# Interpolating a second sample column by matrix products in 10 of 49 sub-blocks, with moved biases and turned-hat copies, in a deformable-convolution, attention and expert kernel

## The edit

In the 10 sub-blocks that use gather slot 3, column 16 is computed densely too, so GpSimd gathers 16 columns there. The copy of the turned hat out of PSUM goes from VectorE to ScalarE. The biases b_out and b_fc2 are added by a matmul of one row of ones with the row of the bias, in PSUM, and VectorE's add and the tile `biased` go. The hats of rows and columns share a tile, so two instructions do what four did. At the end, the last image's logits of the first 24 blocks are read back before its last block is finished, and VectorE writes the last block's logits into place itself. The tables of the scheduler have other numbers (due times, durations, shifts), the ring of tanh is 7856 columns instead of 8152, and a buffer of the end moves to `near_map`.

```diff
-TANH_COLUMNS = 8152
+TANH_COLUMNS = 7856
-ROUTE_AT = (1.395, 5.421, 6.615, 10.365)
-EXPERT_GAP = 0.2662
-COMBINE_GAP = 1.3509
+ROUTE_AT = (0.985, 4.034, 9.466, 11.116)
+EXPERT_GAP = 0.0356
+COMBINE_GAP = 0.4267
...
+DOUBLE = (3,)
+DENSE, DENSE_SUB, DENSE_OF = [], [], {}
+for _k in range(NBLK):
+    _subs = list(range(2 * _k, min(2 * _k + 2, NSUB)))
+    DENSE.append((_subs, NEAR))
+    if any(gather_slot(_t) in DOUBLE for _t in _subs):
+        DENSE.append(([_t for _t in _subs if gather_slot(_t) in DOUBLE], NEAR - 1))
+for _b, (_subs, _tap) in enumerate(DENSE):
+    for _z, _t in enumerate(_subs):
+        DENSE_OF[_t, _tap] = len(DENSE_SUB)
+        DENSE_SUB.append((_b, _z, _t, _tap))
+
+def gathered_columns(t):
+    return GATHERED - (gather_slot(t) in DOUBLE)
...
-DUE_BLOCKS = 24.6322
+DUE_BLOCKS = 24.1808
-CHAIN_URGENT = 2.1809
-SAMPLE_URGENT = 1.2845
-READY = 0.5602
-SHARE = (1.6903, 8.6596, 35.0142)
-CHAIN_BEGIN = 0.746
+CHAIN_URGENT = 1.836
+SAMPLE_URGENT = 1.2209
+READY = 0.5383
+SHARE = (1.8343, 9.5303, 39.0389)
+CHAIN_BEGIN = 0.1908
-STRETCH = {'pe': 1.0887, 'act': 1.0429, 'dve': 1.0283}
+STRETCH = {'pe': 1.072, 'act': 1.0116, 'dve': 1.0237}
...
-SIDE_READER = {"conv": "act"}
+SIDE_READER = {"conv": "act", "hat": "act"}
...
-            return SAMPLES if isinstance(n, int) and n == images - 1 and t >= full else GATHERED
+            return SAMPLES if isinstance(n, int) and n == images - 1 and t >= full else gathered_columns(t)
...
                 elif what == "l_in":
+                    early_cols = (NBLK - 1) * P
+                    sp.wait_ge(block_out[0].sem, block_out[0].after(last, block_out[0].per_image - 2))
+                    sp.wait_ge(block_out[1].sem, block_out[1].after(last, block_out[1].per_image - 1))
+                    sp.wait_ge(scored.sem, scored.after(last, GROUPS_SCORED - 1))
+                    sp.dma_start(score7[:, :early_cols], logits_d[last * E:, :early_cols]).then_inc(last_in, 16)
+                elif what == "l_tok":
                     for ln in block_out:
                         sp.wait_ge(ln.sem, ln.after(last, ln.per_image - 1))
-                    sp.dma_start(score7, logits_d[last * E:, :]).then_inc(last_in, 16)
...
             def add_norm(src, out, residual, s, r):
-                v.tensor_tensor(biased[:r], src, rows[:r, s // 3 * C:(s // 3 + 1) * C], ALU.add)
-                settle()
-                moments(biased[:r], r)
-                v.scalar_tensor_tensor(ln_a[:r], biased[:r], mv[:r, 0:1], affine[:r, s], ALU.subtract, ALU.mult)
+                moments(src, r)
+                v.scalar_tensor_tensor(ln_a[:r], src, mv[:r, 0:1], affine[:r, s], ALU.subtract, ALU.mult)
...
-                    v.scalar_tensor_tensor(off_row[:, :m], off_row[:, :m], -1.0, off_row[:, :m], ALU.mult, ALU.min)
-                    v.scalar_tensor_tensor(off_col[:, :m], off_col[:, :m], -1.0, off_col[:, :m], ALU.mult, ALU.min)
-                    settle()
-                    v.tensor_scalar(off_row[:, :m], off_row[:, :m], -1.0, 1.0, ALU.max, ALU.add)
-                    v.tensor_scalar(off_col[:, :m], off_col[:, :m], -1.0, 1.0, ALU.max, ALU.add)
+                    v.scalar_tensor_tensor(off[:, :m], off[:, :m], -1.0, off[:, :m], ALU.mult, ALU.min)
+                    settle()
+                    v.tensor_scalar(off[:, :m], off[:, :m], -1.0, 1.0, ALU.max, ALU.add)
...
-                elif what == "hat":
-                    m = min(2 * i + 2, NSUB) - 2 * i
-                    wait(hat_turned, n, i)
-                    v.tensor_copy(hatT[:HALF_ROWS, :m].rearrange("p z b r -> p (z b r)"), side_ps[:HALF_ROWS, :2 * P * m])\
-                        .then_inc(hat_copied.sem, 1)
-                    settle().then_inc(side_read, 1)
                 elif what == "near":
+                    _, z, t, tap = DENSE_SUB[i]
                     wait(near_done, n, i)
...
+                    if isinstance(n, int) and n == images - 1 and i == NBLK - 1:
+                        v.tensor_scalar(score7[:, i * P:], side_ps[:E, :r], gate_b[:], None, ALU.add)
...
+                elif what == "hat":
+                    m = len(DENSE[i][0])
+                    wait(hat_turned, n, i)
+                    nc.scalar.activation(hatT[:HALF_ROWS, :m].rearrange("p z b r -> p (z b r)"),
+                                         side_ps[:HALF_ROWS, :2 * P * m], ACT.Copy).then_inc(hat_copied.sem, 1)
+                    nc.scalar.drain().then_inc(side_read, 1)
...
-                    last = mm(chain_ps[:r, :C], chainT[:, :r], w_out[:], start=True, stop=True)
+                    mm(chain_ps[:r, :C], chainT[:, :r], w_out[:], start=True, stop=False)
+                    last = mm(chain_ps[:r, :C], rows[:1, 2 * C:2 * C + r], rows[:1, :C], start=False, stop=True)
...
-                        last = mm(chain_ps[:r, :C], hid[:, c, :r], w_fc2[:, c], start=c == 0, stop=c == HID // P - 1)
+                        mm(chain_ps[:r, :C], hid[:, c, :r], w_fc2[:, c], start=c == 0, stop=False)
+                    last = mm(chain_ps[:r, :C], rows[:1, 2 * C:2 * C + r], rows[:1, C:2 * C], start=False, stop=True)
```

More of the change, by code:

```diff
@@ L202, in last_user @@
             return u
-DUE_BLOCKS = 24.6322
+DUE_BLOCKS = 24.1808
 EARLY_BANKS = 4
-CHAIN_URGENT = 2.1809
-SAMPLE_URGENT = 1.2845
-READY = 0.5602
-SHARE = (1.6903, 8.6596, 35.0142)
-CHAIN_BEGIN = 0.746
+CHAIN_URGENT = 1.836
[3 more added lines that the diff above has]
+CHAIN_BEGIN = 0.1908
 HANDOFF = 0.1
 TENSOR_HANDOFF = 0.1
-STRETCH = {'pe': 1.0887, 'act': 1.0429, 'dve': 1.0283}
+STRETCH = {'pe': 1.072, 'act': 1.0116, 'dve': 1.0237}
 SHIFT = {
[L220 to L224, removed]
+    "offsets": -0.542, "finish": 0.683, "x_in": 0.448, "mlp_out": 0.152, "score": 2.349, "rows": 1.586,
+    "exp": -0.038, "turn_mid": -3.478, "logits": -0.614, "turn_norm": -3.181, "weights": 1.634, "keys": -0.936,
+    "weigh": 0.445, "image_in": -0.32, "hidden": -2.947, "route": -0.205, "project_in": 1.098, "unit": -0.464,
+    "norm2": 2.207, "norm": 0.359, "hat": -1.895, "mix": 0.056, "mask": 0.465, "conv": -0.098, "sample": 0.266,
+    "turn": -2.256, "near": -0.908, "patches": -0.59, "values": 0.783,
@@ L225 @@
 }
 LATE_SHIFT = {
[L227 to L231, removed]
+    "keys": 2.641, "mix": -0.332, "conv": 4.463, "image_in": 2.506, "logits": -1.567, "patches": -0.949,
@@ L232 @@
+    "norm2": 0.254, "finish": -0.02, "mask": -1.072, "turn_norm": -2.494, "turn_mid": 3.244, "project_in": -3.51,
+    "exp": 0.87, "weigh": 0.123, "unit": 1.899, "offsets": -3.327, "norm": 1.143, "values": -0.561,
+    "score": -3.498, "mlp_out": -1.61, "x_in": -7.111, "rows": 1.957, "near": 1.081, "hidden": -3.622,
+    "turn": -1.332, "sample": 1.363, "weights": 0.845, "hat": 10.55, "route": -1.39,
 }
@@ L247 @@
     ("pe", "image_in"): .7, ("pe", "project_in"): 1.9, ("pe", "patches"): .7, ("pe", "conv"): 9.0, ("pe", "offsets"): 1.8,
-    ("pe", "turn"): .35, ("pe", "mix"): .9, ("pe", "turn_mid"): .35, ("pe", "hidden"): 1.9, ("pe", "mlp_out"): 1.4,
+    ("pe", "turn"): .35, ("pe", "mix"): 1.1, ("pe", "turn_mid"): .35, ("pe", "hidden"): 1.9, ("pe", "mlp_out"): 1.6,
     ("pe", "turn_norm"): .35, ("pe", "keys"): .9, ("pe", "route"): .35, ("pe", "logits"): .45,
     ("dve", "image_in"): .7, ("dve", "project_in"): .7, ("dve", "patches"): .8, ("dve", "offsets"): 4.7, ("dve", "weights"): 4.0,
-    ("dve", "rows"): 2.0, ("pe", "hat"): .9, ("dve", "hat"): .8, ("pe", "near"): 1.3, ("dve", "near"): 1.4,
-    ("dve", "weigh"): 3.1, ("dve", "sample"): 2.7, ("dve", "turn"): .35, ("dve", "mix"): 3.65, ("dve", "turn_mid"): .35, ("dve", "mlp_out"): 3.65, ("dve", "norm"): 2.95,
+    ("dve", "rows"): 1.75, ("pe", "hat"): .9, ("act", "hat"): .75, ("pe", "near"): 1.3, ("dve", "near"): 1.4,
+    ("dve", "weigh"): 3.1, ("dve", "sample"): 2.7, ("dve", "turn"): .35, ("dve", "mix"): 3.3, ("dve", "turn_mid"): .35, ("dve", "mlp_out"): 3.3, ("dve", "norm"): 2.95,
     ("dve", "turn_norm"): .35, ("dve", "keys"): 1.1, ("dve", "mask"): .35, ("dve", "finish"): 1.1, ("dve", "norm2"): 2.65, ("dve", "route"): .4, ("dve", "logits"): .4,
@@ L275, in lasts @@
     if engine == "pool":
-        return GATHERED * GATHER_US
+        return gathered_columns(step[1]) * GATHER_US
     tiles = chunks_of(step[1])[step[2]]
@@ L311, in due_times @@
             begin, pace = k + .46, .75
-        due["rows", k] = due["hat", k] = due["sample", 2 * k] - 3.0
-        for t in range(2 * k, min(2 * k + 2, NSUB)):
-            due["near", t] = due["sample", t] - 2.0
         for name, at in zip(CHAIN, CHAIN_AT):
@@ L333, in due_times @@
         free = begin + span
+    for b, (subs, tap) in enumerate(DENSE):
+        due["rows", b] = due["hat", b] = due["sample", subs[0]] - 3.0
+    for v, (b, z, t, tap) in enumerate(DENSE_SUB):
+        due["near", v] = due["sample", t] - 2.0
     return {step: at + SHIFT.get(step[0], 0.0) for step, at in due.items()}
@@ L371, in needs @@
     out["sp", ("map_out",)] = [at(0, "dve", "project_in", NBAND - 1), at(1, "sp", "map_in")]
```

(62 more changed lines are left out.)

42 lines of the change are left out of this document (22 added, 20 removed).

## The program it belongs to

```python
def dcn_core(x_proj, offset, mask_sm):            # 4 groups x 9 taps for each pixel
    ...                                           # ix, iy = pixel + tap + offset
    samp = bilinear_sample(img, iy, ix, Hin, Win)  # 4 corners, weighted
    samp = samp.reshape(N, GROUP, H, W, P, Cg)
    return jnp.einsum('nghwpc,nhwgp->nhwgc', samp, mask_sm).reshape(N, H, W, C)

h = gelu(bn(depthwise_conv(x)))
offset = (h @ w_off + b_off).reshape(N, H, W, GROUP, P, 2)
mask = softmax((h @ w_msk + b_msk).reshape(N, H, W, GROUP, P), axis=-1)
y = dcn_core(x @ w_in + b_in, offset, mask) @ w_out + b_out
x = x + gamma1 * layer_norm(y, ln1_g, ln1_b)
m = gelu(x @ w_fc1 + b_fc1) @ w_fc2 + b_fc2
x = x + gamma2 * layer_norm(m, ln2_g, ln2_b)
t = x.reshape(8, 3136, 128)
a = layer_norm(t)
scores = tanh(a @ W1[:128] at i + a @ W1[128:] at j + b1) @ w2 + b2   # all pairs j < i
t = t + (exp(scores) * strictly_lower / sum) @ a
# experts: softmax of logits over tokens, top 8 tokens of each expert pooled, two-layer MLP,
# outputs given back to the chosen tokens
```

## Baseline

| | before |
|---|---|
| median of 3 runs | 14930.18 us (14914.83 to 14937.66) |
| profiled execution | 14932.13 us, span 14930.3 us |
| mean granted TensorE clock | 0.736 |
| busy PE / weight loads | 7847.3 us (53%) / 3785.1 us (25%) |
| busy DVE / ACT / POOL | 6700.7 us (45%) / 6813.4 us (46%) / 6422.2 us (43%) |
| indirect gathers | 6707 |
| POOL waiting for VectorE's `sample` (L1565) | 6021.2 us in 307 waits |
| DMA | 703.53 MB, mean 47 GB/s |

### Profiler output for the unedited kernel

One profiled execution on the slowest core, in us unless ns is written; L12 is line 12 of the kernel. 1 busy time (PEld: TensorE's weight loads), 2 busy tenths in 40 slices (PEclk: granted clock), 3 DMA queues, 4 the chain that ended last, 5 costly groups with the idle time before them and its releaser, 6 DMA issues.

```text
span 14930.3 us, 162315 instructions
## 1 busy us (share of the span) xinstructions
PE 7847.3 (53%) x48435; PEld 3785.1 (25%) x48435; DVE 6700.7 (45%) x19494; ACT 6813.4 (46%) x8248; POOL 6422.2 (43%) x6711
## 2 busy tenths in 40 slices
PE   3445555455545555455554555545555455444567
PEld 2122222222222222222222222222222222222234
DVE  4444434444444444544444444454444444444333
ACT  0234634445444544455444554444544355443464
POOL 3544444444444444344444444444444444444430
PEclk6667767777777777777777777777777777766778
DMA  2111111111111111111111111111111111112324
GB/s 62 40 51 38 35 38 39 48 39 36 39 40 47 36 39 38 41 46 33 40 37 44 44 35 39 36 48 42 36 38 39 46 40 38 54 61 60 105 57 160
DMA packets 559311, 703.53 MB, mean 47 GB/s; under 512 B 256976, under 2 KB 371536, under 8 KB 556288
## 3 DMA queue, kind: packets, MB, share of 16 engines
q0 software_dynamic: 214624, 439.98, 10.0%
q1 hardware_dynamic: 343808, 252.98, 5.9%
HBM read 579.56 MB, written 112.84 MB: 46 GB/s over the span
## 4 chain that ended last, share of the span: by engine, by line
another core or an unknown queue 37%; DVE 17%; ACT 15%; issue 13%; PE 12%; DVEq 5%; DMA 1%; SPq 0%; ACTq 0%
ACT tanh L1872 13%; DVEq L1339 5%; PE score_ps L2062 5%; DVE pool_mem L1556 3%; PE side_ps L2002 2%; DVE y L1565 1%; PE value_ps L2091 1%; PE side_ps L1972 1%; DVE expoT L1633 1%; ACT L1882 1%; DVE pool_mem L1543 1%; DVE bst L1386 1%; PE turn_ps L1941 1%; ACT expo L1882 1%
## 5 line engine op out<-in xcount | busy, mean ns | idle before, releaser
L1872 ACT ACTIVATE tanh<-key_rep,query 128x896 f32<-128x896 f32 (+7 forms) x6400 | 5563.5, 951 | 4996.5 <-remote 3139.4
L1320 POOL DMA_INDIRECT pool_mem<-patches_odd,pool_mem x3375 | 3228.1, 956 | 4112.3 <-DVE y L1565 3088.1
L1320 POOL DMA_INDIRECT pool_mem<-patches_even,pool_mem x3332 | 3193.8, 959 | 3990.2 <-DVE y L1565 2933.1
L2062 PE MATMUL score_ps<-tanh,score_w 128*32 128x512 f32 (+3 forms) x24320 | 3485.2, 605 | 2084.5 <-ACT tanh L1872 1038.0
L2062 PEld LDWEIGHTS score_ps<-tanh,score_w 128*32 128x32 f32 x24320 | 826.2, 120 | 4109.4 <-issue 2770.2
L2091 PE MATMUL value_ps<-values,expoT 128*128 128x129 f32 (+1 forms) x5200 | 907.9, 318 | 429.9 <-DVE expoT L1633 212.1
L1556 DVE TENSOR_TENSOR pool_mem<-pool_mem 128x384 f32<-128x384 f32 (+1 forms) x2352 | 1089.1, 532 | 12.9 <-issue 7.6
L1565 DVE TENSOR_REDUCE y<-pool_mem 128x64 f32<-128x2304 f32 x392 | 999.1, 2549 | 37.6 <-issue 15.3
L2002 PE MATMUL side_ps<-near_map,hatT 112*64 112x480 f32 x2792 | 823.7, 693 | 349.8 <-DVEq L1339 242.6
L2091 PEld LDWEIGHTS value_ps<-values,expoT 128*128 128x128 f32 (+1 forms) x5200 | 791.8, 223 | 560.6 <-issue 289.4
L1633 DVE COPY expoT<-turn_ps 128x512 f32<-128x512 f32 (+4 forms) x800 | 456.5, 571 | 841.4 <-remote 654.4
(11 more groups left out here) (193 smaller groups left out, 8042.4 us busy)
## 6 DMA issues: line engine op xcount, KB each, us to landing
pool_mem<-in_weight SPq DMA_DIRECT2D x64, 1024.0 KB, 9.2
pool_mem<-patches_odd,pool_mem POOLq DMA_INDIRECT x3375
pool_mem<-patches_even,pool_mem POOLq DMA_INDIRECT x3332
patches_even<-pool_mem SPq DMA_DIRECT2D x104, 256.0 KB, 2.0
patches_odd<-pool_mem SPq DMA_DIRECT2D x104, 256.0 KB
pool_mem<-in_x SPq DMA_DIRECT2D x56, 224.0 KB
x_tok<-in_x SPq DMA_DIRECT2D x192, 64.0 KB
x_d<-x SPq DMA_DIRECT2D x192, 64.0 KB
```

Of the source, the lines that this page charges most:

```text
L1320: pool.indirect_dma_start(gathered[:, b, j * 4 * CG:(j + 1) * 4 * CG], None, patches_flat[int(odd)], bass.IndirectOffsetOnAxis(ap=index[:, ...
L1872: nc.scalar.activation(tanh[:, TANH_AT[ui][0]:TANH_AT[ui][1]], key_rep[:, lo:lo + w], ACT.Tanh, bias=query[:, col:col + 1]).then_inc(tanh_ ...
L2062: last = mm(score_ps[32 * col:32 * col + 32, ci % 2, lo:hi], score_w[:, place], tanh[:, TANH_AT[ui][0] + lo:TANH_AT[ui][0] + hi], start=pl ...
```

## Expected

No single engine is full; holes during gather bursts are 37% of the chain. Gains of 94 (holes), 66 (VectorE), 5 (early logits) and 30 us (side bank) against costs of 56 (ScalarE) and 71 (TensorE) gave 14865 us, between 14690 and 15050.

## Timing with the edit

About level: a run takes 0.38% more time than it did.

The changed kernel takes 14984.77 us (median of 13 runs) against 14930.18 us before: 1.0038 times as long, 95% interval 1.0028 to 1.0048. It is slower by 0.4%, where 0.4% faster was forecast.

What follows compares the result with a forecast made beforehand.

Steps and rivals of the forecast that it cites:

- can move waits either way: Order of the steps on all engines: its effect on waits was given no sign, only the range 14690 to 15050 us.
- a side bank that is freed sooner: Shared side bank, to be freed by an engine less often behind a drain: an allowance of 30 us less.
- 75 gathers fewer give 94 us: GpSimd's bursts: 70 to 80 gathers removed at 1.25 us each, 94 us less if holes last until the burst ends.
- the forecast's strongest way to slower: Between holes TensorE is almost full, so its added 310 us come through whole: about 15090 us; chance of slower 0.31.
- 139 us for 400 matmuls: TensorE: 400 bias matmuls at 0.348 us each, part of its about 310 us of added work.
- a loss of 56 us by ScalarE's share of the chain: ScalarE gains 280 copies, about 170 us; scaled by its part of the chain (15%), this costs 56 us.
- VectorE's 66 us of gain: VectorE loses 135 us net with drains; scaled by its part of the chain (22%), this gives 66 us back.

## Afterwards

### Why the kernel is slower and not faster

The forecast was 14865 us, 0.4% faster, between 14690 and 15050; the kernel became 0.4% slower.

**The main cause is the new schedule: the new order of the steps together with the shorter ring of tanh that it is planned for. The new work, without the second column, is neutral in sum.** On one chip, all of the change takes 1.0078 times the time of the kernel before. The new order, ring and end with the old work take 1.0063 (1.0042 to 1.0084); the old order and ring with the new biases, copies and common hat tile take 0.9996 (0.9985 to 1.0007). The loop shows it best: on that chip an image takes 1760 to 1762 us in the old order, with the copies on ScalarE and the biases on either engine, and 1792 to 1797 us in the new order, with old work or with new. Start and end are shorter in the new order (1798 to 1812 us for the first image against 1852 to 1863, 1864 to 1869 for the last against 1906 to 1914). With the old work the loop loses about 190 us by the new schedule, and start and end give about 110 of them back.

**How much of it is the ring and how much the order stays partly open.** The changed kernel made room for the second column's tables by 296 columns of the ring: 8152 / 896 is 9.1 and 7856 / 896 is 8.8, so ScalarE may be 8 instead of 9 of the 896-column units ahead. With the old ring given back to the new order (old work), the kernel was no slower than before: 0.9983 (0.9974 to 0.9992), against 1.0063 with the short ring. These are different chips, between which the changed kernel's own ratio differs by 0.4%. If all of that is the chips', the ring is worth 0.4%; if none is, 0.8%: by this estimate 60 to 120 us, at least half of the loss. What then remains for the order is between a gain of 0.2% and a loss of 0.2% of the whole kernel: it seems to cost the loop (1805 us an image with the old ring, against 1795 before on a chip of nearly the same speed) and to give that back at start and end. The ring was expected to show as shorter waits at tanh, and it didn't: 4450 us against 4357. So the gain of the ring (or of the slightly shorter tables that went with it) is measured and its path isn't. Which steps of the order cost the loop time wasn't tried.

**What goes with the new order in the loop.** While GpSimd sends its gathers, TensorE's semaphores come late, by 14 to 18 us in the burst that was looked at, so ScalarE goes on only as far as it had room in the ring of tanh and as its order lets it. Its wait at tanh for such a late semaphore rose from 3139 to 4570 us, though all of its idle time stayed the same (8117 and 8093 us). From 4 us after a burst's start to 3.3 us after its end ScalarE is busy 20.5% of the time before and 17.4% after the change (loop images; worked out from the records); between the bursts it is busy 82 and 83%, so what it misses in a burst has to be made up where it is nearly full. That this is how the loop loses its time is argued and not shown. On the chip of the 1.0063 it fits: 22.6% with the old order and 18.4% with the new. But with the new order and the old ring, where the kernel lost nothing, the share is 17.1%. The clock isn't it either: the granted clock fell from 0.736 to 0.731 by the change, but in the run with the old ring it fell from 0.736 to 0.729 without a loss.

**The forecast went by sums of durations, and left the schedule out.** It took the new order as something that "can move waits either way", inside the range, with 30 us in its favour for a side bank that is freed sooner, and it gave the shorter ring no term at all. That is the step that failed. The two are the largest term: about 32 us per image of the loop on one chip, less the shorter start and end, which is 83 us of loss (14758.61 less 14675.29).

**The gathers.** The forecast took it that a burst holds the kernel up to its end, and so that 75 gathers fewer give 94 us. The first half was right: with four gathers fewer in every sub-block the kernel took 1.34 us less for each, and the bursts of the changed kernel, with 71 gathers fewer, are 102 us shorter. But this gain isn't seen in the kernel's time. With the second column taken out, and its gathers back, the ratio was 1.0054 (1.0037 to 1.0071), with the whole change at 1.0038 and 1.0078 on two other chips; without a gain of 94 us it should have been 0.6% above the change's. So the column's own work seems to take back most of it; on one chip the two were not compared.

**TensorE's load, the forecast's strongest way to slower, isn't the main cause.** That TensorE's 310 us come through whole would have given 15090 us; its busy time grew by 379, and 14985 were measured. With the bias matmuls taken back the ratio was still 1.0046. But they were priced too low: 139 us for 400 matmuls, where the trace has 800 records for them (each stands in it twice) and busy time fell by 240 us without them (8226 to 7986). And they aren't free: in the old order the biases on TensorE, with the common hat tile, cost 30 us (14633.52 to 14663.24 on one chip).

**The copies on ScalarE** were priced as a loss of 56 us by ScalarE's share of the chain against part of VectorE's 66 us of gain (ScalarE's busy time grew by 90 us for the 170 expected, VectorE's fell by 92 for 135). Alone in the old order they gave 0.28%, or 42 us (0.9972, 0.9959 to 0.9986), and taken back in the new order they cost: 1.0147. The sign of that step's net was right; weighting by shares of the chain was too rough for its size. The parts don't add up either: with the copies, the biases and the second column all taken back in the new order the ratio was 1.0063, below the 1.0147 of the copies alone.

### What to carry to other kernels

A list-scheduled kernel changes in two ways when work is moved: run the new order with the old work, and the old order with the new work, before crediting or blaming a part. Look at the loop and at start and end apart, since a new order can lose in one and gain in the other. A buffer that lets one engine run ahead of another has a price that no row of busy time shows: here 296 columns less of it went with 0.4 to 0.8% of the time. A wait that grew in one row says little until all idle time of that engine is compared. Removing instructions from a phase that holds all others counts in full, but the work that replaces them can take it back.

### What the runs showed of the hardware that was not expected

- During a burst of indirect gathers from GpSimd, TensorE's semaphore events come late: records that end at 7022.07 and 7026.44 us are signalled at 7038.84 and 7041.89 us, while the burst ran from 7017.4 to 7038.4 us. Only 3% of TensorE's records have a prompt event in bursts, against 86% outside. ScalarE's and VectorE's events are prompt in bursts where the trace has them (all but one of 646, all but three of 412), and about half of them are missing from it. Neither an instruction load nor the data's arrival accounts for it: no instruction packet starts between 7012.98 and 7045.09 us, and the burst's last landing is signalled at 7039.71 us, 2 us ahead of the last held events. What in the chip holds the events wasn't found.
- A gather left out saved 1.34 us, where gathers follow each other at 1.25 us (2096 us for 1568, of one execution at a granted clock of 0.781); 1.26 us of it is the burst itself.
- The ratio of two kernels moves with the chip by as much as the effect under study: 1.0038 (1.0028 to 1.0048) on one, 1.0078 (1.0061 to 1.0096) on another.
